# Attention and routed experts on one core: TensorE's turn regrouped by tile shape, projections in the score banks, a new prologue and routing chain

**Profile.** The page is one execution under the profiler, slowest core; times in us unless marked ns, Lnnn a source line. Parts: engine busy times, 40 slices in busy tenths (PEclk is TensorE's granted clock), DMA queues, the critical chain, the costliest instruction groups (busy, mean ns, idle before and its releaser), DMA issues.

```text
span 190.6 us, 5230 instructions
## 1 busy us (share of the span) xinstructions
PE 154.6 (81%) x2002; PEld 123.2 (65%) x2002; DVE 95.2 (50%) x323; ACT 78.4 (41%) x211; POOL 66.9 (35%) x102
## 2 busy tenths in 40 slices
PE   5748795799999999999999854540899999999920
PEld 1436464487768776678788652200799999999810
DVE  3676257236256425364465332366247676767520
ACT  6313621134543464532523341140256676666700
POOL 5785020920020108310262128540024454645550
PEclk9999999579999999999999975585589999999975
DMA  4973999997138102238210001003451001000000
GB/s 132 276 208 99 305 304 307 307 308 222 27 66 346 59 2 58 41 50 340 79 57 3 3 0 59 32 14 82 120 129 49 31 15 35 26 28 29 24 15 0
DMA packets 19817, 20.43 MB, mean 107 GB/s; under 512 B 3719, under 2 KB 18570, under 8 KB 19537
## 3 DMA queue, kind: packets, MB, share of 16 engines
q1 hardware_dynamic: 8688, 8.94, 16.6%
q10 hardware_dynamic: 9856, 9.01, 15.7%
q0 software_dynamic: 1248, 2.14, 3.5%
HBM read 8.71 MB, written 11.31 MB: 105 GB/s over the span
## 4 chain that ended last, share of the span: by engine, by line
PE 64%; ACT 9%; DVE 6%; issue 6%; POOL 6%; DMA 5%; SPq 0%; POOLq 0%; ACTq 0%; DVEq 0%
PE s_ps L505 12%; PE t_ps L514 11%; PE s_ps L342 9%; PE b_ps L374 7%; PE t_ps L362 4%; PE t_ps L353 4%; POOL x_sorted L925 3%; ACT gexp L612 3%; PE b_ps L409 3%; PE a_ps L385 3%; DVE xn L657 2%; DMA rows<-in_x 2%; ACT v L557 2%; PE a_ps L278 2%; PE a_ps L290 2%
## 5 line engine op out<-in xcount | busy, mean ns | idle before, releaser
L669 DVE TENSOR_REDUCE m_pad<-s_ps 128x16 f32<-128x1024 f32 x16 | 19.5, 1220 | 35.9 <-PE s_ps L342 35.9
L934 POOL DMA_INDIRECT out_x<-res,to_row x23 | 22.4, 975 | 34.0 <-DVE to_row L804 31.6
L505 PE MATMUL s_ps<-xf_t,w_now 128*128 128x128 f32 x184 | 26.5, 290 | 1.5 <-DVE w_now L812 0.8
L925 POOL DMA_INDIRECT x_sorted<-rows,dest x16 | 16.2, 1012 | 30.5 <-DVE rows L718 18.3
L626 ACT ACTIVATE hid_t<-s_ps,w_now 128x128 f32<-128x128 f32 x92 | 26.1, 373 | 0.5 <-PE s_ps L505 0.5
L505 PEld LDWEIGHTS s_ps<-xf_t,w_now 128*128 128x128 f32 x184 | 24.0, 204 | 2.6 <-ACT xf_t L618 1.8
L514 PE MATMUL t_ps<-w,hid_t 128*128 x184 | 24.9, 279 | 0.4 <-ACT hid_t L626 0.4
L603 ACT ACTIVATE p_t<-t_ps 128x1024 f32<-128x1024 f32 x16 | 16.4, 1023 | 21.0 <-PE t_ps L362 20.3
L514 PEld LDWEIGHTS t_ps<-w,hid_t 128*128 128x128 f32 x184 | 22.9, 196 | 0.6 <-issue 0.6
L342 PE MATMUL s_ps<-k,q_diag 64*128 64x128 f32 x256 | 20.1, 301 | 1.1 <-DVE q_diag L663 1.1
L342 PEld LDWEIGHTS s_ps<-k,q_diag 64*128 64x128 f32 x256 | 16.9, 202 | 4.4 <-issue 2.0
(11 more groups left out here) (126 smaller groups left out, 220.1 us busy)
## 6 DMA issues: line engine op xcount, KB each, us to landing
x_sorted<-still ACTq DMA_DIRECT2D x1, 8512.0 KB, 32.0
w<-in_w SPq DMA_DIRECT2D x1, 2064.0 KB, 8.6
w<-in_w SPq DMA_DIRECT2D x1, 2048.0 KB, 8.7
gathered<-x_sorted SPq DMA_DIRECT2D x23, 66.5 KB, 1.9
kv_in<-in_kv_in SPq DMA_DIRECT2D x1, 576.0 KB, 8.2
rows<-in_x SPq DMA_DIRECT2D x2, 256.0 KB, 4.9
rows<-in_x SPq DMA_DIRECT2D x1, 512.0 KB, 9.5
b<-in_b SPq DMA_DIRECT2D x1, 512.0 KB, 8.9
```

Of the source, the lines that this page charges most:

```text
L505: last = mm(s_ps[:, k, c * P:(c + 1) * P], w1_now[:, k, c * P:(c + 1) * P], xf_t[:, k, :], start=True, stop=True)
L669: v.reduce_max(m_pad[:, :].rearrange("p (r u) -> p r u", r=Q4)[:, :, 0:Q4], s_ps[:, :, :].rearrange("p h (y u k) -> p (h y) u k", y=2, k=S ...
L925: g_.indirect_dma_start(out=x_sorted, out_offset=bass.IndirectOffsetOnAxis(ap=dest[:, t:t + 1].bitcast(u32), axis=0), in_=rows[:, t, :], i ...
L934: g_.indirect_dma_start(out=a["out"], out_offset=bass.IndirectOffsetOnAxis(ap=to_row[:, j:j + 1].bitcast(u32), axis=0), in_=res[:, j % NG, ...
```

**Timings so far.**

| what | before |
|---|---|
| median of 3 runs | 193.28 us |
| profiled execution | 192.41 us, span 190.6 us |
| PE busy | 154.6 us (81%) |
| DVE busy | 95.2 us (50%) |
| ACT busy | 78.4 us (41%) |
| POOL busy | 66.9 us (35%) |
| chain that ended last, by engine | PE 64%, ACT 9%, DVE 6%, issue 6%, POOL 6%, DMA 5% |
| of it, ACT `gexp` L612 | 3.3% |
| granted TensorE clock, 60 to 110 us | 1.00 |
| granted TensorE clock, 110 to 125 us | 0.57 |

**Computes.**

```python
x = x + xattn(layernorm(x), ctx)      # x 32x64x128, ctx 32x64x96, float32
#   16 heads of 8; q = x @ Wq.T, k = ctx @ Wk.T, v = ctx @ Wv.T
#   softmax(q k^T / sqrt(8)) v, then @ Wo.T
x = x + ffn(layernorm(x))
#   router: softmax(x @ Wr) over 8 experts, argmax; each token goes to one
#   expert: (gelu(x @ W1 + b1) @ W2 + b2) * p_max, hidden width 512
```

**Change tried.** Scores of tile t are made at the start of turn t instead of one turn ahead. The matmuls of a turn are put in order of the part of the array that they use, and the subtraction of the maximum is cut into two column halves, so that it uses the same tile shape as the turned scores. The output transposes get a move of their own. Extras go to the two banks of the scores, once their maximum is taken, and are spread over turns 0 to 10. Tiles 4 to 11 get their spread queries from GpSimd, and only the last group by DMA. In the prologue the first tile of x is loaded alone, some loads are issued by the other queue, and the larger part of `v2` is cleared by a DMA. Routing has six batches; the logits are scaled on VectorE, so that one exponential serves a batch, and GpSimd takes the inverse root of a batch before it sends the batch before it.

```diff
-BATCHES = [(0, 4), (4, 8), (8, 12), (12, 14), (14, 16)]
-LAG_PV, LAG_PROJ, LAG_ROUTE = 1, 2, 3
-TURNS = TILES + LAG_ROUTE + 1
-EXTRAS = {1: [("q", 1)], 2: [("wr", 0), ("xt", 2)], 3: [("q", 2)], 4: [("v", 1)], 5: [("k", 2)], 6: [("v", 2)],
-          7: [("xt", 3)], 8: [("q", 3)], 9: [("k", 3)], 10: [("v", 3)]}
+BATCHES = [(0, 4), (4, 8), (8, 10), (10, 12), (12, 14), (14, 16)]
+LAG_PV, LAG_PROJ, LAG_TURN = 1, 2, 3
+LAST_ROUTE = TILES + LAG_TURN - 1
+TURNS = LAST_ROUTE + 2
+EXTRAS = {0: [("k", 1)], 1: [("xt", 1)], 2: [("q", 1)], 3: [("v", 1), ("wr", 0)], 4: [("xt", 2)], 5: [("q", 2)],
+          6: [("k", 2), ("xt", 3)], 7: [("v", 2)], 8: [("q", 3)], 9: [("k", 3)], 10: [("v", 3)]}
+
+
+def route_turn(t):
+    return t + LAG_TURN + 1 if t + LAG_TURN < TILES else t + LAG_TURN
...
-            sp.dma_start(rows[:, 0:GT, 0:D], xr[:, 0:GT, :]).then_inc(x_in[0], 16)
-            sp.dma_start(early[:, :], a["early"]).then_inc(early_in, 16)
-            sp.dma_start(rows[:, GT:2 * GT, 0:D], xr[:, GT:2 * GT, :]).then_inc(x_in[1], 16)
-            sp.dma_start(late[:, :], a["late"]).then_inc(late_in, 16)
+            sp.dma_start(rows[:, 0, 0:D], xr[:, 0, :]).then_inc(x_in[0], 16)
+            sp.dma_start(kv_in[:, 0:2 * D + GC], a["kv_in"][:, 0:2 * D + GC]).then_inc(kv_in0, 16)
+            sp.dma_start(rows[:, GT:2 * GT, 0:D], xr[:, GT:2 * GT, :]).then_inc(x_in[2], 16)
             sp.dma_start(kv_in[:, 2 * D + GC:], a["kv_in"][:, 2 * D + GC:]).then_inc(kv_in1, 16)
-            sp.dma_start(rows[:, 2 * GT:, 0:D], xr[:, 2 * GT:, :]).then_inc(x_in[2], 16)
+            sp.dma_start(rows[:, 2 * GT:, 0:D], xr[:, 2 * GT:, :]).then_inc(x_in[3], 16)
             sp.dma_start(consts16[:, :], a["consts16"]).then_inc(const16_in, 16)
-
-            def place_q(g):
-
-                sp.wait_ge(q_out, g)
-                sp.wait_ge(q_zeroed, 2)
-                for h in range(H):
-                    r = slice(h * DK, (h + 1) * DK)
-                    sp.dma_start(q_diag[r, g * GB:(g + 1) * GB, h % Q4, :], q_t[r, g - 1, :].rearrange("p (b s) -> p b s", s=S)).then_inc(q_in[g], 16)
-
+            sp.wait_ge(q_zeroed, 1)
+            blank = q_diag[:, 3 * GB:4 * GB, :, :].rearrange("p b j s -> p (b j s)")[:, 0:GT * H * 2 * VC]
+            sp.dma_start(v2[:, GT:, :, :, :].rearrange("p (g t) h b w -> p g (t h b w)", g=GROUPS - 1),
+                         blank.unsqueeze(1).to_broadcast([P, GROUPS - 1, GT * H * 2 * VC])).then_inc(v2_cleared, 16)
             sp.dma_start(b2[:, :], a["b2"].partition_broadcast(P)).then_inc(ffn_in, 16)
-            place_q(2)
             sp.dma_start(w1[:, :], a["w1"]).then_inc(ffn_in, 16)
-            place_q(3)
             sp.dma_start(w2[:, :], a["w2"]).then_inc(ffn_in, 16)
+            sp.wait_ge(q_out, 3)
+            sp.wait_ge(v2_cleared, 16)
+            for h in range(H):
+                r = slice(h * DK, (h + 1) * DK)
+                sp.dma_start(q_diag[r, 3 * GB:4 * GB, h % Q4, :], q_t[r, 2, :].rearrange("p (b s) -> p b s", s=S)).then_inc(q_in, 16)
...
+                after(pe, max_done, t)
+                for kind, g in EXTRAS.get(t - 1, []):
+                    emptied(kind, g)
...
                 pe.wait_ge(turned_out, t + 1)
                 for jj in range(2):
-                    for r4 in range(Q4):
-                        r = slice(r4 * QR, (r4 + 1) * QR)
-                        ins = mm(t_ps[:, r4, jj * P:(jj + 1) * P], pick[r, jj, :], m_t[r, :], start=False, stop=True, skip_group_check=True)
-                        if jj == 1:
-                            ins.then_inc(st_done, 1)
+                    for b in range(2):
+                        for r4 in range(Q4):
+                            r = slice(r4 * QR, (r4 + 1) * QR)
+                            ins = mm(t_ps[b * S:(b + 1) * S, r4, jj * P:(jj + 1) * P], pick[r, jj, b * S:(b + 1) * S], m_t[r, :],
+                                     start=False, stop=True, skip_group_check=True)
+                            if jj == 1:
+                                ins.then_inc(st_done, 1)
...
-            turn_xn(a_ps, 0, 1)
-            project_v(t_ps[:, 1, 0:2 * D], 0, 2)
             pe.wait_ge(xt_out, 1)
             project_q(b_ps[:, 0:P], 0, 1)
+            project_v(t_ps[:, 1, :], 0, GT).then_inc(v_done, 1)
             turn_xn(t_ps[:, 2, :], 1, GT)
-            scores(0)
-            project_v(t_ps[:, 1, 2 * D:4 * D], 2, 4).then_inc(v_done, 1)
-            pe.wait_ge(xt_out, 2)
-            project_q(t_ps[:, 3, 0:3 * P], 1, GT)
-
-            held = ("xt0", 0)
-            for t in range(TURNS):
-                if t < TILES + LAG_ROUTE:
-                    if t > 0:
-                        free_a(*held)
-                    turn_block(t)
-                    held = ("turn", t)
-                if valid(t + 1):
-                    scores(t + 1)
+
+            for t in range(TILES):
+                w, o, x = t - LAG_PV, t - LAG_PROJ, t - LAG_TURN
+                scores(t)
                 if t == 0:
-                    pe.wait_ge(kv_in1, 16)
+                    pe.wait_ge(xt_out, 2)
                     pe.wait_ge(spread_done, 1)
-                    project_k(b_ps[:, :], 1)
-                else:
+                    project_q(b_ps[:, 0:3 * P], 1, GT)
+                if valid(o):
+                    pe.wait_ge(turned_out, t)
+                    turn_o(o).then_inc(ot_done, 1)
+                if t > 0:
                     if t == 1:
-                        pe.wait_ge(k_out, 4)
+                        pe.wait_ge(spread_done, GT)
+                        pe.wait_ge(v2_set0, 1)
+                    if t == GT + 1:
                         pe.wait_ge(v2_set, 1)
-                    if t == LAG_ROUTE:
+                    results_read(t)
+                    last = weigh(w)
+                    if valid(o):
+                        pe.wait_ge(ot_out, o + 1)
+                        last = project_o()
+                    for u in routed(t):
                         pe.wait_ge(wrc_out, 1)
-                    result_block(t)
-                for kind, g in EXTRAS.get(t, []):
-                    free_a(*held)
-                    extra(kind, g)
-                    held = (kind, g)
-                if valid(t):
-                    if t == 0:
-                        pe.wait_ge(late_in, 16)
-                        pe.wait_ge(v_out, 2)
-                        pe.wait_ge(xt_out, 2)
-                        pe.wait_ge(spread_done, GT)
-                    after(pe, exp_done, t)
-                    scores_turned(t)
-                    take_max(t)
+                        last = project_router(u)
+                    for n in rank_batch(t):
+                        last = rank(n)
+                    last.then_inc(b_done, 1)
+                if valid(x):
+                    turn_x(x)
+                turn_max(t).then_inc(turned, 1)
+                for i, (kind, g) in enumerate(EXTRAS.get(t, [])):
+                    extra(s_ps[:, i, :], kind, g)
                 if t == 0:
-                    free_a(*held)
-                    extra("xt", 1)
-                    held = ("xt", 1)
+                    pe.wait_ge(late_in, 16)
+                    pe.wait_ge(v_out, 2)
+                    pe.wait_ge(k_out, 2)
+                    pe.wait_ge(xt_out, 2)
+                after(pe, exp_done, t)
+                scores_turned(t)
+                take_max(t)
+
+            for t in range(TILES, TURNS):
+                w, o, x = t - LAG_PV, t - LAG_PROJ, t - LAG_TURN
+                results_read(t)
+                pe.wait_ge(turned_out, min(t, LAST_ROUTE + 1))
+                if t == TILES:
+                    for u in routed(t)[:-1]:
+                        project_router(u)
+                if valid(o):
+                    last = turn_o(o)
+                if valid(x):
+                    last = turn_x(x)
+                if t <= LAST_ROUTE:
+                    last.then_inc(turned, 1)
+                if valid(w):
+                    last = weigh(w)
+                if t <= LAST_ROUTE:
+                    pe.wait_ge(turned_out, t + 1)
+                if valid(o):
+                    last = project_o()
+                for u in routed(t)[-1:]:
+                    last = project_router(u)
+                for n in rank_batch(t):
+                    last = rank(n)
+                last.then_inc(b_done, 1)
...
+            def gate(n):
+
+                t0, t1 = BATCHES[n]
+                act.wait_ge(scaled_done, n + 1)
+                go(gexp[:, 0:t1 - t0, :].rearrange("p t e -> p (t e)"), scaled[:, 0:t1 - t0, :].rearrange("p t e -> p (t e)"), ACT.Exp).then_inc(gexp_done, 1)
+
+            for t in range(TILES):
+                o, x = t - LAG_PROJ, t - LAG_TURN
+                if valid(o):
+                    act.wait_ge(ot_done, o + 1)
+                    go(o_t, a_ps[:, 0:P], ACT.Copy).then_inc(ot_out, 1)
+                act.wait_ge(turned, t + 1)
+                c = P if valid(x) else 2 * P
```

(188 more changed lines are left out.)

99 lines of the change are left out of this document (40 added, 59 removed).

**Effect.** The kernel now needs 10.2% less time.

The changed kernel takes 174.19 us (median of 4 runs, 172.89 to 175.76) against 193.3 us before (192.68 to 194.44): ratio 0.8983, 95% interval 0.891 to 0.9055.

The account below looks back on a forecast made before the run. The prediction took TensorE to bound the kernel between its first scores and last routing step. Turns 5, prologue 4, later transposes 3 and end 4 sum to 16 us off 193.28, giving 177.5 us, range 171 to 186.

Parts of the forecast that it names:

- TensorE's turns: First scores to last routing step: hidden moves, regrouping by tile shape and one exponential per batch together save 5 us.
- the start: Prologue and third turn: 4 us from the DMA clear and lone first tile, 3 us from later transposes.
- the prologue: Before the first scores at 12.95 us: clearing by DMA and loading x's first tile alone save 4 us.
- The early stall: Third turn, 31.0 to 34.6 us: TensorE's wait on VectorE goes with transposes two turns later, 3 us.
- The routing chain: At the end: inverse root and exponentials precede the rank, last moves wait less for ScalarE; 4 us net.
- The predicted new wait: Turn 17: ScalarE's gate ahead of the move gives some gain back, already counted in the end's 4 us net.
- The strongest way to the other side: Scores in their own turn: uncovered serial chain costs 1 us in each of 16 turns, near 199 us; slower 0.04.
- the doubled matmuls: Subtraction of the maximum: twice the matmuls, 0.4 us each, part of the way to near 199 us.

**Why the prediction was right.**

The forecast was 177.5 us, a gain of 16 us; 19 were measured. The sum held because its terms erred in opposite directions, and that is luck: 5 us were put on TensorE's turns, which gave under 1 us from turn 4 on, and 7 us on the start, which gave 12.77.

**The main cause of the gain is the start.** By the fourth large exponential the changed kernel is 12.77 us ahead (32.04 against 44.81 us), of 18.4 us in the span. The one part of it shown to be large by undoing it is the clear of the value tile. While GpSimd cleared it, three normalisations on VectorE took 3.62 us instead of 0.86, TensorE stood idle for 2.56 us behind them, and the first scores then ran in 2.08 us instead of 1.16. With the clear alone put back on GpSimd the changed kernel took 180.31 us instead of 174.19, and its first exponential came at 19.08 us instead of 14.61. Measured against the kernel before, run beside each, the two differ by 4.5 us (ratios 0.9215 and 0.8983). The prediction had 4 us for the prologue, 6.85 were measured at the first exponential; it priced the wait and not the slower matmuls after it. The Trainium skill, "SBUF — State Buffer", section "SBUF: two separate sides", says that VectorE, in its two-port modes, and GpSimd share one pair of SBUF ports, which an instruction holds to its end; the trace agrees, since one normalisation took 2,965 ns against a median of 344, beside a GpSimd clear of 2.97 us.

**The clear is shown to be worth this only in the changed kernel.** Put by itself into the kernel before, it shortened the normalisations just as much, but the times spread around the old one (189.06 to 199.60 us), and in the profiled execution the first three tiles' scores ran at half speed all the same, without that wait. So the wait is not all that decides their speed; what else does is not shown. In the old order, with each tile's scores made one turn ahead, the first exponential also stands behind the scores of the second tile and the spread of its queries: 17.08 us for the spread and 17.82 us for the scores on the chain; the new order has neither there.

**The early stall was named rightly, and the stretch around it gained more than its term.** The third group's transposes waited 3.4 us for VectorE, and the turn they stood in took 10.09 us; the prediction gave 3 us for later transposes. Moving them one turn later in the kernel before cut that turn to 6.02 us, but gained 3.4 us in all, because the scores of tile 4 then waited for GpSimd's spread; in the changed kernel these scores come a turn later. Putting the transposes back in turn 2 of the changed kernel cost 1.3 us, which is not clear of the noise; an unexplained gap of 1.89 us in TensorE stands in the one execution and not in the other, and hides part of the price. Turns 1 to 3 together gained 5.92 us, and 4.0 of these were still there with the transposes put back: they come from something else in the change, and what it is was not isolated.

**The turns were the wrong term.** 5 us were predicted for TensorE's turn: 0.3 us for each extra whose move hides under the turned scores, 0.2 us in other turns from the tile shapes, and the rest from fewer exponentials. Turns 4 to 15 together gained 0.86 us, and the routing chain alone, with its one exponential per batch, gave 0.74 us there in the old order. A key extra holds the chain for 2.31 us from its first matmul to the next block in both kernels: the old move already ran under the turned scores and the subtraction of the maximum, and it is still longer than they are. A plain turn went from 4.70 to 4.63 us at best, and three others took 4.67 to 4.95: subtracting the maximum in two column halves takes 0.55 us instead of 0.66, and the rest is the same TensorE work. Eight extras instead of seven lie in these turns, so like for like it is a little more. The Trainium skill, "TensorEngine Tiling (Array Packing)", section "Key Properties", says that a change of tiling mode drains TensorE; the rows leave about 0.1 us a turn for it and do not tell it from the smaller tiles themselves, so the order that groups modes was no large gain here.

**The routing chain was sized well.** Predicted 4 us, measured 3.62 us between the last exponential and the landing of the last scatter. Put alone into the kernel before, the routing chain shortened this stretch from 20.61 to 16.27 us and gave a ratio of 0.9727 (0.962 to 0.9835). The predicted new wait, ScalarE's gate ahead of the move of turn 17, did not show in the changed kernel: that move was released by TensorE. Another took its place, 1.86 us in which turn 17's first matmul waited for VectorE's logits.

**The strongest way to the other side**, an exposed chain of maximum, transpose, move and exponential of 1 us a turn, did not occur: the maximum runs under the weighting, and the move under the turned scores. Nor did the doubled matmuls cost anything: the group takes 0.55 us instead of 0.66.

Left open: clear, later transposes, routing chain and eight warm-up matmuls together, in the kernel before, reached 185.9 us at best, about 12 us short of the changed kernel. 9.5 of these are missing before the fourth exponential. That they belong to the new order of the start (scores in their own turn, GpSimd's spreads earlier against their use) is read from the chains and not isolated; no run undid that order alone, nor the loads. The other 3 us or so are missing in turns 4 to 15, where the old order with these parts took 66.76 us: there the scores of tile 8 waited 0.90 us for queries spread by DMA, which the changed kernel has from GpSimd, and TensorE ran slower for a while (granted clock 0.86 from 88 to 100 us). The two warm-up matmuls that the changed kernel adds explain little: with six instead of eight it took 175.34 us.

**What to carry to other kernels.**

A wait early in a kernel costs more than its length when TensorE's matmuls run slower after it; look at the duration of the same matmuls before and after the wait, and price both. When one instruction takes many times its median beside another engine's fill of the same length (here 2,965 ns against 344), try the fill elsewhere; here a DMA made it. A part that does nothing clear alone in the old kernel can be worth several us in the new one, so undo parts from the new kernel too. A total that comes true is no proof of its terms: divide the gain by stretches and compare each. Before hiding a move behind other work, check whether it was already behind it: compare the distance between the same two points of the chain in both orders.

**What the runs showed that was not expected.**

The same sixteen score matmuls take 1.1 or about 2.1 us, and the rate at the start differs between executions of the same first instructions: with eight warm-up matmuls the changed kernel's first key projection took 1.02 us, and 1.91 and 1.92 us in its variants with the early transposes and with the clear on GpSimd. From 34.5 to 38 us of the kernel before, after TensorE had waited 3.4 us, the granted clock reads 0.50, the lower level of 1.2 GHz, and the turned scores take 1.09 us instead of 0.62. But in the stretch from 12 to 15.2 us it reads 1.00 while the scores take 2.08 us: at the start the rows' durations tell more than that column. The Trainium skill, "TensorE: Matmul & The Clock Gate", section "What's actually happening", says that the array's default is the throttled level and that activity releases it; the durations agree, with the kernel before's first key projection at 2.08 us and its scores at 2.08 and later 1.1 us.

```profile
12.00:15.20 3.20, 2.81 (x20) 2.18 (x19) 0.92 (x7) 0.49 (x1) 2.76 (x5) 1.00 0.25 96
...
34.50:38.00 3.50, 3.44 (x39) 2.15 (x40) 0.00 (x0) 0.60 (x1) 3.50 (x8) 0.50 1.02 306
```

Columns: the stretch, its length, busy time of PE, PEld, DVE, ACT and POOL with instructions, granted clock, DMA share, GB/s.

The gap of 1.89 us at 20.64 us in the changed kernel has no releaser in the profile. With the clear put back on GpSimd, a gap of 1.58 us stands at the same instruction, and with six warm-up matmuls one of 1.31 us one matmul later; with the early transposes there is none. Its cause is open.
